# Packing the pair products of a field-interaction tower into six groups of 128 rows and one of 56 rows on two row tiles, in blocks of 64 samples

### Which function is being tuned?

```python
e = jnp.stack([tbl_0[ids[:, 0]], ..., tbl_38[ids[:, 38]]], axis=1)      # 2048 x 39 x 16
Xi, res = e, []
for W in (W0, W1):                                  # W0: 39*39 x 128, W1: 39*128 x 128
    z = jnp.einsum('bmd,bnd->bdmn', e, Xi)
    z = z.reshape(z.shape[0], z.shape[1], 39 * Xi.shape[1])
    Xi = jnp.einsum('bdp,po->bod', z, W)
    res.append(Xi)
z = jnp.sum(jnp.concatenate(res, axis=1), axis=-1)
h = jnp.concatenate([z, dense_ctx], axis=1)         # 2048 x 272
h = jnp.maximum(h @ W_top1 + b_top1, 0.0)           # 512
h = jnp.maximum(h @ W_top2 + b_top2, 0.0)           # 256
y = h @ W_top3
```

### What was edited?

The rows of a transposed tile grow from 117 to 128: eleven more fields are put behind the three copies. With them, other rotations and four slots instead of five, six groups of 128 products hold all pairs but 56. These 56 are the seventh product, of two inputs of their own (`left_in`). Two chunks are now handled together as one block of 64 samples, each half with its own PSUM bank. The 56 left-over rows of one half stand on partitions 0 to 55, those of the other on 64 to 119, so one VectorE product and two matmuls on different row tiles of TensorE serve both halves. Slot copies are made once per block and are twice as wide; six smaller DMAs a block fill `left_in`. The programs of SyncE, ScalarE and VectorE, loops before, are written out. The places of the other work among the steps are set anew, and the rows of tile 1 are turned behind block 1, not within it.

```diff
-ROTATIONS = ((0, 1, 6, 31, 0), (0, 2, 12, 23, 13), (0, 3, 7, 22, 0))
-SLOTS = 5
-SLOT_PARTS = [0, PARTS, PARTS, PARTS, PARTS - 1]
-SLOT_PAIRS = ((0, 1), (0, 2), (1, 2), (0, 3), (1, 3), (2, 3), (0, 4))
+MORE = P - ROWS
+ROTATIONS = ((0, 1, 6, 31), (0, 3, 7, 22), (0, 29, 27, 11))
+SLOTS = 4
+MORE_FIELDS = (16, 29, 27, 1)
+SLOT_PIECES = [[], *([(j * FIELDS, FIELDS + (MORE if j == PARTS - 1 and u < 3 else 0), ROTATIONS[j][u]) for j in range(PARTS)]
+                     + ([(ROWS, MORE, MORE_FIELDS[u])] if u == 3 else []) for u in range(1, SLOTS))]
+SLOT_PAIRS = ((0, 1), (0, 2), (1, 2), (0, 3), (1, 3), (2, 3))
 GROUPS = len(SLOT_PAIRS)
-LAST, LAST_ROWS = GROUPS - 1, 2 * FIELDS
+STEPS = GROUPS * HALVES
+LEFT_FIRST, LEFT_DISTANCE, LEFT_PAIRS = 38, 13, 17
+LEFT_ROWS = FIELDS + LEFT_PAIRS
+LEFT_HALF = P // HALVES
+LEFT_PIECES = ((0, 0, LEFT_ROWS, LEFT_FIRST), (1, 0, FIELDS, LEFT_FIRST),
+               (1, FIELDS, LEFT_PAIRS, LEFT_FIRST + LEFT_DISTANCE))
...
+DISTANCE_AT, HOT_AT, LOOK_AT, CHOOSE_AT = 0, 3, 6, 8
+MOMENTS_AT = (3, 7)
+LEFT_AT = 7
+LEFT_PRODUCT_AT = 4
+MASKS_AT = 8
+ROWS_AT = 10
+TURNS_AT = 3
+READ_AT = 8
+CIN2_AT = 9
+CIN2_STEP = 3
+RESULT_AT = 10
...
+            def rotate(block):
+
+                b = block % 2
+
+                sp.wait_ge(cols_done, QUARTERS * (tile_of(block) + 1))
+
+                at_least(sp, pairs_done, STEPS * (block - 1))
                 for u in range(1, SLOTS):
+                    for to, count, at in SLOT_PIECES[u]:
+                        sp.dma_start(slots[to:to + count, b, u - 1, :],
+                                     base_of(block)[at:at + count, :]).then_inc(slot_loaded[b][u], 16)
+
+                at_least(sp, left_done, block - 1)
+                sp.wait_ge(left_ready, 1)
+                for half in range(HALVES):
+                    for side, to, count, at in LEFT_PIECES:
+                        to += half * LEFT_HALF
+                        sp.dma_start(left_in[to:to + count, b, side, :],
+                                     base_of(block, half)[at:at + count, :]).then_inc(left_loaded[b], 16)
...
+                if quarter == 0:
+
+                    at_least(act, turned, QUARTERS * tile)
+                    nc.scalar.copy(rows[:, :, ROWS:], by_dim[:, :, MORE_FIELDS[0]:MORE_FIELDS[0] + MORE])
...
+            def run_block(block):
+                tile, odd = tile_of(block), block % TILE_BLOCKS == 1
+                following = turning(block)
+                for step in range(STEPS):
+                    if step == DISTANCE_AT and looking(block):
+                        take_distance(looking(block))
+                    if following and not turned_behind(following):
+                        if step < TURNS_AT:
+                            repeat_rows(following, step + 1)
+                            if step + 1 == QUARTERS - 1:
+                                write_rows(following)
+                        elif step < TURNS_AT + QUARTERS:
+                            store_cols(following, step - TURNS_AT, turn_ps)
...
+                    if looking(block) and step == ROWS_AT and not turned_behind(looking(block)):
+                        repeat_rows(looking(block), 0)
...
+                for half in range(HALVES):
+                    store_x1(block, half)
...
-            over_pairs(act, superblock)
-            c = N_SUPER * CHUNKS - 1
-            store_x1(c, CHUNKS - 1)
-            store_moments(c, CHUNKS - 1)
+            for block in range(BLOCKS):
+                run_block(block)
+            for chunk in range(CHUNKS - HALVES, CHUNKS):
+                store_moments(chunk)
...
+            def multiply_left(block):
+
+                b = block % 2
+                dve.wait_ge(left_loaded[b], 16 * HALVES * len(LEFT_PIECES) * (block // 2 + 1))
+
+                at_least(dve, left_used, block)
+                nc.vector.tensor_tensor(left[:, :], left_in[:, b, 0, :], left_in[:, b, 1, :], ALU.mult).then_inc(left_done, 1)
...
+            for block in range(BLOCKS):
+                for step in range(STEPS):
+                    multiply(block, step)
+                    if step == LEFT_PRODUCT_AT:
+                        multiply_left(block)
...
+            def cin1(block, step):
+
+                n = STEPS * block + step
+                group, half = step // HALVES, step % HALVES
+                pe.wait_ge(pairs_done, n + 1)
+                if group == 0:
+
+                    at_least(pe, x1_done, HALVES * (block - 1) + half + 1)
                 for j in range(SUBS):
...
+                    last = mm(cin1_ps[half][:, j * OUT:(j + 1) * OUT],
+                              pairs[:, n % PAIR_BUFS, j * P:(j + 1) * P], w0_sb[:, group, :],
+                              start=(group == 0 and j == 0), stop=(group == GROUPS - 1), skip_group_check=True)
                 last.then_inc(pairs_used, 1)
...
+            def cin1_left(block):
+
+                pe.wait_ge(left_done, block + 1)
+                for j in range(SUBS):
+                    for half in range(HALVES):
+                        at = slice(half * LEFT_HALF, half * LEFT_HALF + LEFT_ROWS)
+                        last = mm(cin1_ps[half][:, j * OUT:(j + 1) * OUT], left[at, j * P:(j + 1) * P],
+                                  w0_sb[at, GROUPS, :], start=False, stop=False, skip_group_check=True)
+                last.then_inc(left_used, 1)
...
+            for block in range(BLOCKS):
+                tile, following = tile_of(block), turning(block)
+                for step in range(STEPS):
+                    if following and not turned_behind(following) and 0 <= step - TURNS_AT < QUARTERS:
+                        turn_next(following, step - TURNS_AT)
+                    cin1(block, step)
+                    if step in MOMENTS_AT and block:
+                        sum_moments(HALVES * (block - 1) + MOMENTS_AT.index(step))
+                    if step == LEFT_AT:
+                        cin1_left(block)
...
+                    at = (STEPS * (block % TILE_BLOCKS) + step - CIN2_AT) * CIN2_STEP
+                    if tile and at >= 0:
+                        cin2(tile - 1, range(at, min(FIELDS, at + CIN2_STEP)))
...
+                if following and turned_behind(following):
+                    for quarter in range(QUARTERS):
+                        turn_next(following, quarter)
+            for chunk in range(CHUNKS - HALVES, CHUNKS):
+                sum_moments(chunk)
```

More of the change, by code:

```diff
@@ L41 @@
 CHUNK = 32
+HALVES = 2
 COLS = CHUNK * DIM
@@ L80, with turned_behind, top_step @@
 GATHERED = len(GATHERS) * 16
[L81 to L113, removed]
+DISTANCE_AT, HOT_AT, LOOK_AT, CHOOSE_AT = 0, 3, 6, 8
[9 more added lines that the diff above has]
+RESULT_AT = 10
+def turned_behind(tile):
+    return tile == 1
+def top_step(block, step):
+    end = block == BLOCKS - 1
+    if block % 4 == 2 and block > 4 and step in (1, 4):
+        return block // 4 - 1, (1, 4).index(step)
+    if block % 4 == 0 and block >= 8 and step in (1, 4):
+        return block // 4 - 2, 2 + (1, 4).index(step)
+    if end and step in (1, 5):
+        return N_SUPER - 2, 2 + (1, 5).index(step)
+    return None
 def tower(nc, dense_t, ids, looked_ids, tables, looked_tables, turned_rows, pair_w, w1, w_top1a, w_top1b, b_top1, w_top2, b_top2, w_top3,
@@ L149, in tower @@
         emb = sb("emb", [P, 2, 2, FIELDS * DIM])
[L150 to L153, removed]
+        rows = sb("rows", [P, DIM, P])
+        cols = sb("cols", [P, 2, TILE * DIM])
+        slots = sb("slots", [P, 2, SLOTS - 1, HALVES * COLS])
+        left_in = sb("left_in", [P, 2, 2, COLS])
+        left = sb("left", [P, COLS])
+        pairs = sb("pairs", [P, PAIR_BUFS, COLS])
         x1_sb = sb("x1_sb", [P, 2, SUBS * OUT])
@@ L213, in at_least, with emb_of, base_of, tile_of @@
         def at_least(eng, semaphore, value):
-            if not isinstance(value, int) or value > 0:
+            if value > 0:
                 eng.wait_ge(semaphore, value)
[L218 to L257, removed]
+        def emb_of(tile):
+            return emb[:, tile // 2 % 2, tile % 2, :]
+        def base_of(block, half=None):
+            first = block % TILE_BLOCKS * HALVES * COLS + (half or 0) * COLS
+            return cols[:, block // TILE_BLOCKS % 2, first:first + (HALVES if half is None else 1) * COLS]
+        def tile_of(block):
+            return block // TILE_BLOCKS
+        def turning(block):
+            tile = tile_of(block) + 1
+            return tile if block % TILE_BLOCKS == 1 and tile < TILES else None
+        def looking(block):
+            tile = tile_of(block) + 1
+            return tile if block % TILE_BLOCKS == 0 and tile < TILES else None
         block = ctx.enter_context(nc.Block())
@@ L305, in store_y @@
             def store_y(s):
-                at_least(sp, y_done, s + 1)
-                sp.dma_start(out[bass.ds(s * SUPER, SUPER), :].rearrange("b o -> o b"),
+                sp.wait_ge(y_done, s + 1)
```

(161 more changed lines are left out.)

167 lines of the change are left out of this document (49 added, 118 removed).

### What did one profiled run look like?

The page is one execution under the profiler, slowest core; times in us unless marked ns, Lnnn a source line. Parts: engine busy times, 40 slices in busy tenths (PEclk is TensorE's granted clock), DMA queues, the critical chain, the costliest instruction groups (busy, mean ns, idle before and its releaser), DMA issues.

```text
span 833.7 us, 18962 instructions
## 1 busy us (share of the span) xinstructions
PE 746.8 (90%) x7584; PEld 715.5 (86%) x7584; DVE 349.3 (42%) x502; ACT 278.1 (33%) x395; POOL 558.1 (67%) x564
## 2 busy tenths in 40 slices
PE   0017579898999999999999999999999999999988
PEld 0017579898999999999999999999999999999987
DVE  2205335363544545454545444454545454444320
ACT  2121222424343434243342434342433434343221
POOL 6877777777777777777777777777777777710000
PEclk9997778999999999999999999999999999999999
DMA  8335363646465554637364555546363745544200
GB/s 245 75 24 127 82 91 101 101 113 97 118 87 124 100 103 113 102 99 108 101 96 117 86 126 97 112 111 98 102 105 98 100 113 90 122 76 113 75 1 1
DMA packets 125391, 82.34 MB, mean 99 GB/s; under 512 B 85674, under 2 KB 94898, under 8 KB 125172
## 3 DMA queue, kind: packets, MB, share of 16 engines
q1 hardware_dynamic: 41348, 66.39, 27.6%
q10 hardware_dynamic: 66048, 10.23, 11.5%
q0 software_dynamic: 17920, 4.62, 9.8%
HBM read 19.15 MB, written 5.12 MB: 29 GB/s over the span
## 4 chain that ended last, share of the span: by engine, by line
PE 76%; POOL 17%; issue 6%; ACT 1%; DMA 1%; ACTq 0%
PE cin_ps L618 40%; POOL emb L337 17%; PE cin_ps L643 16%; PE mom_ps L631 7%; PE turn_bank L657 3%; PE turn_bank L666 3%; PE turn_bank L596 3%; PE turn_bank L604 1%; PE turn_bank L673 1%; PE mom_ps L755 0%; PE turn_bank L658 0%; DMA ids_sb<-in_ids 0%; ACT rows L362 0%; DMA emb<-in_tbl,ids_sb 0%; PE cin_ps L747 0%
## 5 line engine op out<-in xcount | busy, mean ns | idle before, releaser
L337 POOL DMA_INDIRECT emb<-in_tbl,ids_sb x560 | 557.9, 996 | 174.0 <-issue 170.4
L618 PE MATMUL cin_ps<-w_sb,pairs 117*128 117x128 f32 (+1 forms) x3584 | 467.6, 279 | 14.0 <-DVE pairs L525 14.0
L618 PEld LDWEIGHTS cin_ps<-w_sb,pairs 117*128 117x128 f32 (+1 forms) x3584 | 436.1, 195 | 21.2 <-issue 11.0
L525 DVE TENSOR_TENSOR pairs<-cols,slots 117x512 f32<-117x512 f32 (+1 forms) x256 | 177.6, 694 | 322.6 <-PE cin_ps L618 245.1
L643 PE MATMUL cin_ps<-moments,w_sb 128*128 128x128 f32 x1248 | 194.8, 280 | 0.0
L525 DVE TENSOR_TENSOR pairs<-slots 117x512 f32<-117x512 f32 x192 | 133.0, 694 | 107.6 <-PE cin_ps L618 93.5
L643 PEld LDWEIGHTS cin_ps<-moments,w_sb 128*128 128x128 f32 x1248 | 165.0, 193 | 3.6
L397 ACT COPY moments<-mom_ps 128x1280 f32<-128x1280 f32 x64 | 78.4, 1225 | 201.4 <-PE mom_ps L631 195.0
L596 PE MATMUL turn_bank<-ident_sb,rows 128*117 128x128 f32 x244 | 39.2, 286 | 55.4 <-ACT rows L362 50.6
L362 ACT COPY rows<-emb 128x468 f32<-128x468 f32 x64 | 60.7, 1001 | 81.0 <-DMA emb<-in_tbl,ids_sb 81.0
L596 PEld LDWEIGHTS turn_bank<-ident_sb,rows 128*117 128x117 f32 x244 | 32.7, 190 | 56.8 <-issue 51.1
(11 more groups left out here) (49 smaller groups left out, 151.4 us busy)
## 6 DMA issues: line engine op xcount, KB each, us to landing
slots<-cols SPq DMA_DIRECT2D x704, 78.0 KB
emb<-in_tbl,ids_sb POOLq DMA_INDIRECT x560
turned_rows<-rows ACTq DMA_DIRECT2D x16, 312.0 KB
x0t<-turned_rows ACTq DMA_DIRECT2D x16, 312.0 KB
wide_ids<-in_looked_ids SPq DMA_DIRECT2D x16, 256.0 KB, 6.0
w_sb<-in_w SPq DMA_DIRECT2D x1, 2496.0 KB, 16.9
moments<-in_pair_w SPq DMA_DIRECT2D x1, 819.0 KB
top1a_sb<-in_w_top1a SPq DMA_DIRECT2D x1, 512.0 KB, 15.8
```

Source lines behind the costliest of these rows:

```text
L337: pool.indirect_dma_start(out=emb[:, s % 2, t, f * DIM:(f + 1) * DIM], out_offset=None, in_=tables[f], in_offset=bass.IndirectOffsetOnAxis ...
L525: nc.vector.tensor_tensor(pairs[:r, nk % PAIR_BUFS, :], slot[a][:r], slot[b][:r], ALU.mult).then_inc(pairs_done, 1)
L618: last = mm(cin1_ps[k % 2][:, j * OUT:(j + 1) * OUT], pairs[:r, (GROUPS * k + g) % PAIR_BUFS, j * P:(j + 1) * P], w0_sb[:r, g, :], start=( ...
```

### What were the times without the change?

| what | value |
|---|---|
| time, median of 3 runs | 836.08 us (835.9 to 836.48) |
| the profiled execution: time, span | 835.6 us, 833.7 us |
| TensorE matmuls, busy | 746.8 us (90%) |
| GpSimd, busy | 558.1 us (67%) |
| VectorE, busy | 349.3 us (42%) |
| ScalarE, busy | 278.1 us (33%) |
| matmuls of the first layer (L618), busy | 467.6 us, x3584 |
| matmuls of the second layer (L643), busy | 194.8 us, x1248 |
| gathers (L337), busy | 557.9 us, x560, and 170.4 us idle put down to issue |
| slot copies | x704, 78.0 KB each |
| granted TensorE clock, mean | 0.977 of full speed |

### Faster or slower?

New time over old: 1.022, so slower.

| | before | after |
|---|---|---|
| time, median | 836.28 us | 855.68 us (855.2 to 857.88) |
| ratio, 95% interval | | 1.022 (1.019 to 1.025) |
| span of the profiled execution | 833.7 us | 854.0 us |
| TensorE matmuls busy | 746.8 us | 737.1 us |
| VectorE busy | 349.3 us | 317.3 us |

A forecast was written before the change was run, and what follows sets the result against it. TensorE (45.7 us a tile) and GpSimd's gathers (45.5) ran neck and neck, with gathers binding after the change. Savings of 2.0 us at the end and 1.4 us from gather pace, together 3.4, gave 832.7 us, range 827 to 838.

The forecast's parts named there:

- TensorE would become faster than the gathers: Steady tiles: TensorE drops to about 43.9 us a tile, below the 45.5 us of a tile's 35 gathers.
- it would wait for them in every tile: Steady tiles: TensorE, at about 43.9 us, catches up with the gathers at 45.5 us and waits in every tile.
- the landing of the last gather, about 2 us of ScalarE work, and three blocks: Last tile: row copy 1.3 us and store 0.6 us follow the gather; TensorE resumes 1.1 us earlier, three blocks remain.
- the forecast's terms: After TensorE resumes: three blocks 2.7 us shorter, moved second-layer fields cost 0.8 us, second moments product about 1.0 us net.
- the gathers' pace: GpSimd's gathers: two of 28 VectorE products a tile go, 6% of the slowdown, easing the pace by some 1.4 us.
- The left-over group: TensorE, each block: half of 1.79 us goes if row tiles run side by side, 0.9 us a block, 1.8 a tile.
- The rival named for the slower side: Each tile's start waits 2.5 us for wider, reloaded slots; TensorE's period passes 46 us, about 843 us; slower 0.15.

### Why was the prediction wrong?

It forecast 832.7 us and faster; the time was 855.7 us, slower by 2.2% (interval 1.9% to 2.5%).

**The main cause.** In this kernel GpSimd's 560 gathers run as one unbroken row, 1.25 us each at best, and a gather that starts while a VectorE product of two SBUF operands is running takes longer, by the rest of the product less 0.12 us. The change moved the products in time so that more gathers meet one: the mean gather went from 996 to 1033 ns, the delays in all (each gather's time over 0.945 us) from 28.7 to 49.1 us, the last gather's end from 732.3 to 752.8 us, and the span from 833.7 to 854.0 us. Cutting the products to 8 of 512 columns brought the gather to 953 ns and the changed kernel to 823.4 us, with every copy and gather in place. The Trainium skill, "SBUF — State Buffer", section "Who interferes with whom", says that a VectorE instruction with two SBUF inputs contends with a GpSimd instruction that reads SBUF; the trace agrees, with 0.04 to 0.50 us lost a meeting. It also says there of the shared ports that "it's an exclusive lock", which fits the gather that comes second, as it loses nearly the whole rest of the product. The other way round the cost was small: where the two began within 0.04 us of each other, the product took up to 0.76 us against 0.69 and the gather lost nothing, and a product that began 0.14 us behind a gather's start took its 0.69.

**Step by step.**

- That TensorE would become faster than the gathers was right. That it would wait for them in every tile was so in part: in the twelve tiles of the steady part it waited eight times, 1.1 to 3.2 us each. The chain of waits went from 76% TensorE to 67% GpSimd, and TensorE was idle 18 us of 565 in the steady part, against 3 of 545.
- That the time is then the landing of the last gather, about 2 us of ScalarE work, and three blocks was right in form: the gather landed at 755.20, TensorE went on at 757.24, 2.0 us later. The rest took 96.8 us, where the forecast's terms give 94.9.
- **The step that failed is the gathers' pace.** The prediction let it ease by 1.4 us, because VectorE has 26 products a tile instead of 28. This one term is 21.8 us off, of the 23.0 us by which the forecast missed. It took the slowdown as proportional to VectorE's busy share. It is set by where products lie when gathers start, and went the other way by 20.4 us with VectorE's busy time down from 349.3 to 317.3 us. The figures were there to be read: in the kernel before, delays were zero for most gathers and up to 0.5 us for some, which a slowdown in proportion to busy time does not give.
- **What moved the products** is, most likely for more than half of it, the number of second-layer fields behind each step of the first layer. In the kernel before, two fields put the products 1.34 us apart, next to the gathers' 1.25, so that they drift along behind the gathers' starts; three, in the changed kernel, put most of them 1.56 to 2.00 us apart. In the kernel before, three fields in place of two, one number, gave 860.7 us, ratio 1.0288 (1.0258 to 1.0317), with 35.5 us more of delays. In the changed kernel two fields in place of three (with the moments products and two stores moved as well) gave 844.2 us, with 12.1 us less. The remaining 8 us of delays over those of the kernel before fall in the second-layer stretch of a tile, where the products of the changed kernel still bunch (29% of their distances are under 0.8 us, against none before); what bunches them stays open.
- The left-over group was over-valued. The forecast took half of 1.79 us a block. The 16 records on two row tiles take 1.09 us (773.31 to 774.40), so 0.7 us a block is saved, 1.4 a tile; with the products cut, TensorE's period went from 45.7 to 44.4 us a tile. The Trainium skill, "TensorEngine Tiling (Array Packing)", section "Theoretical Speedup", has up to 2 for a small dimension of at most 64; measured here, 1.79 to 1.09, is 1.6.
- The cost of turning tile 1 behind block 1, some 13 us of TensorE idle early on, was not in the sum. In the changed kernel it costs next to nothing, since the gathers set the end and never pause; with the products cut to 8 columns it eats two thirds of what TensorE gains, and the changed kernel is only 6.3 us ahead of the one before.
- The rival named for the slower side, slots that arrive late at each tile's start, is not what happened: in the 565 us from 190 to 755 us TensorE waited 0.2 us for products, and with the same slot copies the kernel took 823.4 us once the products were cut. The forecast's 843 us was nearer to the result by another road.

The windows of the kernel before show how little room there was: 414.91 us of gathers in 545 us with 0.30 us of issue between them is an engine that never rests, at a busy share of 76%.

### What carries over to other kernels?

When a gather engine runs without a pause and its period is within a few per cent of the bottleneck's, list single instructions of both engines over a tile before any work is moved, and look at what each long one overlaps; a mean hides it. Changing the rhythm of VectorE's two-operand instructions, even by interleaving other TensorE work differently, can then cost more than the TensorE time that is saved. Sum the instruction times over their minimum in both traces: here that one sum (28.7 and 49.1 us) gave the whole difference of the spans.

### What did the runs show of the hardware that had not been expected?

A gather was held only where VectorE was running an operation of a certain kind when it started, and by the end of that operation less the gather's start less 0.12 us: 0.04 to 0.50 us, within 0.02 us in all 210 cases from 200 us on in the kernels before and after. None was delayed while VectorE was idle throughout it (71 before, 106 after).

What VectorE runs matters. In the same two kernels 18 gathers began inside its reduction, and eight inside a product with one input in PSUM, with over 0.2 us of it to go, and none was delayed. But with the pair products of the kernel before cut to 8 columns, all six gathers that began inside a `tensor_scalar` with a single input (bf16 in SBUF, 0.43 us long) with over 0.25 us to go took 0.14 to 0.25 us longer. One of them, first VectorE, then GpSimd:

```profile
301.01 0.43 DVE L535 TENSOR_SCALAR high_hot<-distance 128x512 f32<-128x512 bf16 x1
```
```profile
301.06 1.20 POOL L339 DMA_INDIRECT emb<-in_tbl,ids_sb  x1 [0.31 <-issue]
```

With the products cut to 8 columns the gathers come at 1.25 us each, also in the changed kernel, whose DMA engines were busy 59% of the time from 190 to 708 us.
